# Two layers on one core: layer one's first sequences and weights prepared in layer zero's last iteration

### Which function is being tuned?

```python
x = L0_attn_hidden_states                      # 8 x 256 x 256
xn = _layernorm(x)
s = _L0_attn_ref(xn, ...)   # qkv = silu(xn @ Wqkv); linear attention with decay, 32 heads of 64;
                            # attn = rmsnorm(attn over 2048) * norm_w; (sigmoid(xn @ Wg) * attn) @ Wo
g = _silu(_L0_ffn_ref(xn, ...))   # per-token int8 quantisation, one 256 x 256 product, fp16
x = x + s * g
xn = _layernorm(x)
s = _L1_attn_ref(xn, ...)   # causal softmax attention, 16 heads of 16
g = _silu(_L1_ffn_ref(xn, ...))   # 8 experts, top 2, and a shared expert, hidden 128
x = x + s * g
```

### What does the change do?

Sequences 0 to 3 (tiles 0 to 7, in two groups of four tiles) are brought through root, branch and addition in the last iteration of layer zero. Group 0 also gets moments, power and centring there, and its two sequences are turned and split at layer zero's end; the branch and the centred values are written over `acc` in place. The layer one weights `wqkv` are split in the same iteration, by ScalarE and GpSimd. The int8 layer's last part moves behind the last gates. Filler products fall from 10 to 4 in layer zero's end, and the 7 ahead of layer one's first projection go. In layer one, sequences 2 and 3 begin at their moments, 4 to 7 at their branch, and a turn of the loop now turns the sequence two ahead. The split tokens keep one place in both layers, so the places of several tiles in SBUF shift; declarations and renamed waits are left out below.

```diff
@@ -97,14 +98,17 @@
...
+        with nc.sbuf_tensor("wqkv_hi", [P, CH, QKVR], F32R) as wqkv_hi, \
+                nc.sbuf_tensor("wqkv_lo", [P, CH, QKVR], F32R) as wqkv_lo:
+            pass
         with ExitStack() as layer0:
             def sb(name, shape, dt):
                 return layer0.enter_context(nc.sbuf_tensor(name, shape, dt))
 
+            decay = sb("decay", [P, HEADS0, 2 * P], F32)
...
@@ -493,17 +502,46 @@
                         add_squares(t - 1, (s - 1) % BODY)
                     if s in (1, 2):
                         split_out_weights(2 * it + s - 1, s - 1)
-                    if last and s == BODY - 1:
-                        first_sequence()
-
-            def first_sequence():
-
-                pool.wait_ge(ms_first_done, 1)
-                pool.tensor_tensor(rms_first[:], ms_first[:], half[:, 0:BT], ALU.pow).then_inc(rms_first_done, 1)
-                pool.wait_ge(branch_first_done, 1)
-                pool.tensor_tensor(x[:, 0:BT, :], x[:, 0:BT, :], xn[:, 0:BT, :], ALU.add).then_inc(x1_first_done, 1)
-                pool.wait_ge(moment_step, 2 * GT + 2 + 2 * BT)
-                pool.tensor_tensor(rstd1[:, 0:BT], var[:, 0:BT], half[:, 0:BT], ALU.pow).then_inc(rstd_first_done, 1)
+                    if last and s == 4:
+                        first_roots(0)
+                        split_qkv(0)
+                    if last and s == 5:
+                        split_qkv(1)
+                        first_add(0)
+                    if last and s == 6:
+                        first_roots(1)
+                        first_power()
+                    if last and s == 7:
+                        first_centre()
+                        first_add(1)
+
+            def first_roots(g):
+
+                pool.wait_ge(ms_first_done, g + 1)
+                m = slice(GT * g, GT * g + GT)
+                pool.tensor_tensor(rms_first[:, m], ms_first[:, m], half[:, 0:GT], ALU.pow).then_inc(rms_first_done, 1)
+
+            def split_qkv(v):
+                pool.wait_ge(wqkv_high, v + 1)
+                part = slice(v * 2 * HID, QKVR if v else 2 * HID)
+                pool.tensor_tensor(wqkv_lo[:, :, part], wqkv[:, :, part], wqkv_hi[:, :, part].bitcast(F32),
+                                   ALU.subtract).then_inc(wqkv_split, 1)
+
+            def first_add(g):
+                pool.wait_ge(branch_first_done, g + 1)
+                m = slice(GT * g, GT * g + GT)
+                pool.tensor_tensor(x[:, m, :], x[:, m, :], acc[:, m, :], ALU.add).then_inc(x1_first_done, 1)
+
+            def first_power():
+                pool.wait_ge(moment_step, 2 * GT + 2 + 2 * GT)
+                pool.tensor_tensor(rstd1[:, 0:GT], var[:], half[:, 0:GT], ALU.pow).then_inc(rstd_first_done, 1)
+
+            def first_centre():
+
+                pool.wait_ge(rstd_first_done, 1)
+                for m in range(GT):
+                    pool.tensor_scalar(acc[:, m, :], x[:, m, :], mv1[:, m, 0:1], rstd1[:, m:m + 1],
+                                       ALU.subtract, ALU.mult).then_inc(first_centred, 1)
 
             pool.wait_ge(cleared, 16)
             pool.wait_ge(moment_step, 2 * GT + 1)
...
@@ -612,6 +650,19 @@
                         high_x(2 * s + 1)
                     if more and s % 2:
                         values(t + 1, s + 1)
+                    if last and s in (3, 4):
+                        high_qkv(s - 3)
+
+            def high_qkv(v):
+
+                act.wait_ge(wqkv_in, 16)
+                part = slice(v * 2 * HID, QKVR if v else 2 * HID)
+                act.activation(wqkv_hi[:, :, part], wqkv[:, :, part], ACT.Copy).then_inc(wqkv_high, 1)
+
+            def first_high_x(b):
+                act.wait_ge(first_turned, b + 1)
+                act.activation(xn_hi[:, :, b * SEQ:(b + 1) * SEQ],
+                               bank[1 + 2 * b][:].rearrange("p (c n) -> p c n", c=CH), ACT.Copy).then_inc(first_high, 1)
 
...
@@ -623,6 +674,8 @@
             steps(STEPS // BODY - 1, True)
             square(STEPS - 1, BODY - 1)
             high_gated(STEPS - 1, BODY - 1)
+            for b in range(2):
+                first_high_x(b)
 
         @block.vector
         def _(dve):
...
@@ -751,36 +804,35 @@
                                              ALU.subtract, ALU.mult)
                 last.then_inc(xn_done, 1)
 
-            def first_squares():
-
-                dve.wait_ge(squares_summed, BT)
-                dve.tensor_scalar(ms_first[:], bank[1][:, 0:BT * WIDE:WIDE], 1.0 / (HEADS0 * D0), 1e-5, ALU.mult, ALU.add)\
-                    .then_inc(ms_first_done, 1)
-
-            def first_branch():
-
-                dve.wait_ge(acc_done, 2 * (STEPS - BODY + 2))
-                dve.wait_ge(rms_first_done, 1)
-                for m in range(BT):
-                    last = dve.scalar_tensor_tensor(xn[:, m, :], acc[:, m, :], rms_first[:, m:m + 1], g16[:, m, :],
+            def first_squares(g):
+
+                dve.wait_ge(squares_summed, GT * (g + 1))
+                dve.tensor_scalar(ms_first[:, GT * g:GT * g + GT], bank[SCORE[3]][:, 3 * P:3 * P + GT * WIDE:WIDE],
+                                  1.0 / (HEADS0 * D0), 1e-5, ALU.mult, ALU.add).then_inc(ms_first_done, 1)
+
+            def first_branch(g):
+
+                dve.wait_ge(rms_first_done, g + 1)
+                for m in range(GT * g, GT * g + GT):
+                    last = dve.scalar_tensor_tensor(acc[:, m, :], acc[:, m, :], rms_first[:, m:m + 1], g16[:, m, :],
                                                     ALU.mult, ALU.mult)
                 last.then_inc(branch_first_done, 1)
 
             def first_moments():
                 dve.wait_ge(x1_first_done, 1)
-                for m in range(BT):
+                for m in range(GT):
                     dve.bn_stats(stats[:, m, :], x[:, m, :]).then_inc(moment_step, 1)
-                dve.wait_ge(moment_step, 2 * GT + 1 + BT)
-                for m in range(BT):
+                dve.wait_ge(moment_step, 2 * GT + 1 + GT)
+                for m in range(GT):
                     dve.bn_aggr(mv1[:, m, :], stats[:, m, :]).then_inc(moment_step, 1)
-                dve.wait_ge(moment_step, 2 * GT + 1 + 2 * BT)
-                dve.tensor_scalar(var[:, 0:BT], mv1[:, 0:BT, 1], 1e-5, None, ALU.add).then_inc(moment_step, 1)
-
-            def first_centre():
-                dve.wait_ge(rstd_first_done, 1)
-                for m in range(BT):
-                    dve.tensor_scalar(xn1[:, m, :], x[:, m, :], mv1[:, m, 0:1], rstd1[:, m:m + 1],
-                                      ALU.subtract, ALU.mult)
+                dve.wait_ge(moment_step, 2 * GT + 1 + 2 * GT)
+                dve.tensor_scalar(var[:], mv1[:, 0:GT, 1], 1e-5, None, ALU.add).then_inc(moment_step, 1)
+
+            def first_low_x(b):
+                dve.wait_ge(first_high, b + 1)
+                c = slice(b * SEQ, (b + 1) * SEQ)
+                dve.tensor_tensor(xn_lo[:, :, c], bank[1 + 2 * b][:].rearrange("p (c n) -> p c n", c=CH),
+                                  xn_hi[:, :, c].bitcast(F32), ALU.subtract)
 
             def low_x(i):
                 dve.wait_ge(x_high, i + 1)
...
@@ -799,29 +851,33 @@
 
                         dve.wait_ge(sums_cleared, 1)
                         dve.wait_ge(tables_masked, 1)
-                    if not more:
-                        first_squares()
                     if s or not first:
                         gates(t - 1, (s - 1) % BODY)
                     for j in range(4):
+                        if last and s in (4, 6) and j == 3:
+                            dve.wait_ge(scored, 4 * t + 4)
+                            first_squares(s // 2 - 2)
                         decays(t, j, 2 * it + s % 2)
                     if late(it, s):
                         low_x(2 * s)
                     if more:
                         low_queries(t + 1)
+                    else:
+                        first_branch(1)
                     if s >= 2 or not first:
                         accumulate(t - 2, (s - 2) % BODY, 0)
                     if more:
                         low_keys(t + 1)
-                    if not more:
-                        first_branch()
                     if s >= 2 or not first:
                         accumulate(t - 2, (s - 2) % BODY, 1)
-                    if not more:
-                        first_moments()
                     if late(it, s):
                         low_x(2 * s + 1)
-                    int8_layer(it, s)
+                    if more:
+                        int8_layer(it, s)
+                    if last and s == 5:
+                        first_branch(0)
+                    if last and s == 6:
+                        first_moments()
                     if s == BODY - 1 and not last:
                         for i in range(2):
                             out_weights(2 * it + 2 + i, i, it + 1)
@@ -836,9 +892,11 @@
                 steps(it)
             steps(STEPS // BODY - 1, True)
```

(207 more changed lines are left out.)

38 lines of the change are left out of this document (6 added, 32 removed).

### What did one profiled run look like?

One profiled execution on the slowest core, in us unless ns is written; L12 is line 12 of the kernel. 1 busy time (PEld: TensorE's weight loads), 2 busy tenths in 40 slices (PEclk: granted clock), 3 DMA queues, 4 the chain that ended last, 5 costly groups with the idle time before them and its releaser, 6 DMA issues. The chain is left out here.

```text
span 1057.1 us, 23015 instructions
## 1 busy us (share of the span) xinstructions
PE 989.7 (94%) x8013; PEld 828.7 (78%) x8013; DVE 687.3 (65%) x1601; ACT 558.1 (53%) x1316; POOL 413.1 (39%) x420
## 2 busy tenths in 40 slices
PE   4999999999999999999999999978789889989897
PEld 3888888888888888888888888767666688876665
DVE  6867566656656665664665665667687635558877
ACT  7545445545545545554544555334558835566553
POOL 6424234233323323332431422377535620016652
PEclk9999999999999999999999999977989989999989
DMA  6500100100100100100100000020101235533220
GB/s 209 213 1 1 51 1 2 50 0 0 50 0 0 50 0 0 50 0 0 50 0 0 0 2 1 1 81 1 60 16 60 80 97 172 161 112 87 86 87 24
DMA packets 29037, 49.07 MB, mean 46 GB/s; under 512 B 3293, under 2 KB 23773, under 8 KB 28893
## 3 DMA queue, kind: packets, MB, share of 16 engines
q1 hardware_dynamic: 25899, 39.81, 11.4%
q0 software_dynamic: 3072, 8.39, 2.5%
HBM read 34.43 MB, written 18.87 MB: 50 GB/s over the span
## 5 line engine op out<-in xcount | busy, mean ns | idle before, releaser
L474 POOL TENSOR_TENSOR gated_lo<-gated,gated_hi 128x512 fp32r<-128x512 f32 x64 | 82.9, 1295 | 357.8 <-ACT gated_hi L579 357.8
L660 DVE SCALAR_TENSOR_TENSOR gated<-th,two 128x512 f32<-128x512 f32 x64 | 43.9, 687 | 128.1 <-ACT sq L584 123.7
L670 DVE TENSOR_TENSOR acc<-bank,acc 128x512 f32<-128x512 f32 x128 | 88.0, 689 | 42.3 <-PE bank L990 42.3
L854 PE MATMUL bank<-xn_hi,w_hi 128*128 128x512 f32 x254 | 106.7, 420 | 1.0 <-ACT q L534 1.0
L640 DVE TENSOR_TENSOR aw<-two,decay 128x256 f32<-128x256 f32 x256 | 105.7, 413 | 0.0
L854 PE MATMUL bank<-xn_lo,w_hi 128*128 128x512 f32 x254 | 100.1, 394 | 0.0
L854 PE MATMUL bank<-xn_hi,w_lo 128*128 128x512 f32 x254 | 99.4, 391 | 0.0
L943 PE MATMUL two<-aw,v 128*64 128x256 f32 (+1 forms) x1024 | 97.3, 332 | 0.0
L647 DVE TENSOR_TENSOR q_lo<-q,q_hi 128x512 fp32r<-128x512 f32 x64 | 52.0, 813 | 65.1 <-ACT q_hi L538 65.0
L943 PEld LDWEIGHTS two<-aw,v 128*64 128x64 f32 x1024 | 63.4, 136 | 26.9 <-issue 0.2
L1989 ACT ACTIVATE prob<-two,nmax 128x256 f32<-128x256 f32 x128 | 61.0, 476 | 43.0 <-DVE nmax L1656 42.8
(11 more groups left out here) (282 smaller groups left out, 2949.1 us busy)
## 6 DMA issues: line engine op xcount, KB each, us to landing
w_stage<-in_w SPq DMA_DIRECT2D x16, 640.5 KB, 4.9
parts<-xs SPq DMA_DIRECT2D x28, 256.0 KB, 2.2
wqkv<-rows SPq DMA_DIRECT2D x20, 256.0 KB, 2.8
raw<-in_w SPq DMA_DIRECT2D x4, 768.0 KB, 4.5
x<-in_x SPq DMA_DIRECT2D x4, 512.0 KB, 6.0
yg<-parts SPq DMA_DIRECT2D x8, 256.0 KB, 2.7
out<-xo SPq DMA_DIRECT2D x7, 256.0 KB, 2.2
wqkv<-in_wqkv SPq DMA_DIRECT2D x1, 776.0 KB, 9.6
```

What stands on the lines that cost most here:

```text
L474: pool.tensor_tensor(gated_lo[:, s % 2, :], gated[:], gated_hi[:, s % 2, :].bitcast(F32), ALU.subtract).then_inc(gated_split, 1)
L670: dve.tensor_tensor(part, out[:], part, ALU.add).then_inc(acc_done, 1)
L854: last = pe.matmul(out, a[:, i, c, cols], b[:, c, toks], start=(c == 0 and a is w_hi and b is xn_hi), stop=(c == CH - 1 and a is w_lo))
```

### What were the times without the change?

| what | number |
|---|---|
| time, median of 3 runs | 1060.67 us |
| time of the profiled execution | 1058.96 us |
| span of the profile | 1057.1 us |
| busy: TensorE, VectorE, ScalarE, GpSimd | 989.7, 687.3, 558.1, 413.1 us |
| 660 to 680 us: TensorE busy, granted clock | 20.00 us, 1.00 |
| 680 to 700 us: TensorE busy, granted clock | 17.58 us, 0.83 |
| 700 to 720 us: TensorE busy, granted clock | 12.58 us, 0.72 |
| 720 to 740 us: TensorE busy, granted clock | 17.47 us, 0.86 |

### What was predicted before the run?

The prediction took GpSimd to bound the first stretch of layer one. From 1060.7 us it took 12 and added 1.5, giving 1050.2; perhaps 1 us more from TensorE's clock made 1049 us, range 1045 to 1056.

### What happened to the run time?

The edit saved 0.77% of the run time.

The changed kernel takes 1053.37 us, a median of 19 runs (1050.15 to 1059.58), against 1061.69 us before (19 runs, 1059.65 to 1067.48). The ratio is 0.9923 with a 95% interval of 0.9909 to 0.9938, so the change is worth about 8.2 us. The seam in what follows is the start of layer one, and the last centring is GpSimd's centring of sequence 7. Each trace shows one launch, with the scatter of that launch in it.

A forecast was written before the change was run, and what follows sets the result against it.

The forecast's parts named there:

- GpSimd sets the pace behind the seam: First stretch of layer one: GpSimd, not TensorE, sets the pace; adding, power and centring one sequence repeats every 6.03 us.
- GpSimd is done 14 us earlier: First stretch of layer one: GpSimd's last centring ends at 731 us, against 745.4 before.
- TensorE can use 12 of them: Layer one's first stretch: TensorE's own work per round is near 5 us, so only 12 of 14 us count.
- The first projection 2.4 us earlier, inside these 12: Start of layer one: first projection moves from 693.9 to 691.5 us, already counted in the 12 us gain.
- Layer zero ends 1 us later, and 0.5 for TensorE: Layer zero's end: added GpSimd centring and adding make it 1 us longer; weights' copies may cost TensorE 0.5 us.
- TensorE's clock gives back 1 us: Behind the seam: TensorE's clock, fallen to 0.72 and 0.86, stays higher as idle time shrinks, perhaps 1 us more gained.

### Why was the prediction right in direction and range, and its gain of 12 us came out as 8?

The main cause is shown for the first stretch of layer one: it is paced by GpSimd, and the change takes GpSimd's work out of it. GpSimd is busy 32.7 us instead of 44.2 from the seam between the layers to its last centring, and that centring ends 40.54 us behind the seam instead of 54.98. Of these 14.4 us, 4.2 are left behind in the last turns of the loop and 3.0 are paid ahead of the seam: 14.4 - 4.2 - 3.0 = 7.2 us at the end of sequence 0. By the medians the whole launch gains about 8.2 us (1061.69 to 1053.37 us, ratio 0.9923, 0.9909 to 0.9938). The forecast was 1049 us with a range of 1045 to 1056.

That 7.2 and 8.2 lie so close is in part chance. The two traces differ by 1.9 us at the end (1058.96 and 1056.99 us): the one of before is faster than each of the 19 timed runs of its kernel, the other is slower than all but two of the 19 of its kernel. Both traces have the same mean granted clock of TensorE, 0.976. The timed runs have not: it is 0.972 in the median of 17 further runs of the kernel before and 0.979 in that of the 19 of the changed one.

- **GpSimd sets the pace behind the seam: right.** Its shortest rounds of adding, power and centring were 6.03 us before and are 5.84 after (711.29 to 717.13). Three more additions of 1.0 us each in them put off the last centring by 3.0 us, counted from the power of sequence 4. Cutting the centring of sequences 4 to 7 down to one channel brought it 6.3 us forward.
- **GpSimd is done 14 us earlier: right.** It measured 14.4, counted from the seam. The forecast had 40 us from the seam to the last centring's end, and 40.54 were measured. It said that sequences 0 and 1 leave this stretch, but 0 had no centring there before either; its sum goes over what is left and does not suffer from that.
- **TensorE can use 12 of them: the step that failed.** It used 10.3 (62.00 to 51.74 us behind the seam). The forecast put a price of 5 us on a turn of TensorE, but not this: the loop now turns the tokens of the sequence two ahead, so three copies of probabilities follow the last centring instead of two, and 11.2 us pass from it to the last of them, against 7.0. This reading rests on the order in the code and the count of copies; no kernel that turns only one ahead was run. With the centring of sequences 4 to 7 cut, four copies and 15.3 us followed the last centring, and the last copy came only 2.2 us earlier. So what is taken from GpSimd soon stops counting.
- **The first projection 2.4 us earlier, inside these 12: half right.** The projection follows the seam at once (0.04 us, before 3.55). What that is worth by itself is not shown. With the weights split behind the seam again, the first scores came 2.9 us later and the kernel took 1055.2 us against 1053.4, whose intervals overlap. But GpSimd's first power behind the seam also came 2.25 us later there, and TensorE had its full clock where the trace of the changed kernel has the half. In the changed kernel the scores wait for constants that VectorE makes from biases which land at 696.5, 3.3 us behind the seam.
- **Layer zero ends 1 us later, and 0.5 for TensorE: mis-sized.** It ends 3.0 us later, counted from GpSimd's split at 646 us, the last point that both kernels share (46.77 instead of 43.74). The 0.5 us for the copies of the weights were nothing: with the weights split behind the seam it is 46.78. The mechanism was right, GpSimd's centring and adding ahead of its last split, at 5.31 and 2.36 us where 5 and 2.5 were forecast. But they began only at 681.5: the split of the step before came at 679.03 instead of 676.49, because VectorE now takes the moments of four tiles (1.95 us) ahead of that step's gate, and TensorE sums squares inside the steps (1.08 us each time). The last split came at 689.12, and 686.5 was forecast. With the addition of 2.36 us moved behind the seam, the seam came 1.5 us earlier and the last centring 2.45 us later, counted from it; with the centring there cut to one channel, 3.06 us shorter, the seam came 1.5 us earlier as well.
- **TensorE's clock gives back 1 us: not settled, and perhaps too small.** In the pair of traces the granted clock was 0.83 in 680 to 700 us before and 0.87 after, 0.72 and 0.79 in 700 to 720, 0.86 and 0.83 in 720 to 740. It fell to half 5 us behind the seam, where the first scores took 1.65 us and not 0.92. But the mean clock of the whole launch rose from 0.972 to 0.979 in the medians of the timed runs, and among the 19 runs of the changed kernel 0.001 more goes with 0.8 us less (0.974 at 1059.57 us, 0.980 at 1050.35). By this an estimate from these runs puts 5 to 6 of the 8.2 us beside the higher clock. Whether the change raises the clock by cutting waits, or how much of the gain would be left without it, no run here shows.

The windows of the kernel after, with busy time of TensorE, its weight loads, VectorE, ScalarE and GpSimd, then the granted clock, the share of DMA and GB/s:

```profile
679.00:685.00 6.00, 2.62 (x24) 2.12 (x25) 6.00 (x14) 1.09 (x3) 5.96 (x5) 0.97 0.00 0
685.00:690.00 5.00, 4.70 (x25) 3.79 (x25) 3.29 (x6) 1.81 (x3) 5.00 (x4) 0.70 0.00 0
690.00:698.00 8.00, 5.61 (x44) 5.32 (x44) 4.74 (x18) 1.53 (x3) 6.18 (x13) 1.00 0.28 62
698.00:703.00 5.00, 4.42 (x22) 4.05 (x22) 2.30 (x8) 2.09 (x9) 4.90 (x6) 0.53 0.94 327
703.00:708.00 5.00, 4.70 (x24) 3.94 (x24) 3.50 (x8) 2.34 (x11) 4.92 (x9) 0.50 0.00 0
708.00:713.00 5.00, 5.00 (x42) 4.68 (x42) 4.93 (x14) 2.97 (x15) 1.95 (x3) 0.95 0.02 3
```

TensorE was busy 2.6 of 6 us ahead of the first fall, with waits of 1.5 and 1.9 us, and 5.6 of 8 us ahead of the second. These are the two levels, 1.2 and 2.4 GHz, that the Trainium skill names in "TensorE: Matmul & The Clock Gate", section "What's actually happening"; the stretch at 0.50 and that at 1.00 agree with it. In the kernel with three more additions, whose layer zero and head are the same, TensorE had not fallen there: the clock was 1.00 in 690 to 700 us and the first scores took 0.92 us.

What stays open: for the kernel before there is one trace, and its own scatter is not known. In three traces of the changed layer zero the distance from the split at 646 us to the seam is 46.75 to 46.77 us, so the 3.0 us there are the change. How the gain at the end of sequence 0 becomes the gain of the whole launch is not shown. Why the clock falls where it does in one run and not in another was not tried either.

### What carries over to other kernels?

Work taken out of a paced stretch pays only as far as the next limit, so look for what follows the last piece of the pacing engine: here 4.2 of 14.4 us stayed behind, with one more turn of the loop behind the last centring. Work moved ahead of a barrier is free only in the gaps of the engine that takes it. In the last step before the barrier GpSimd had no gap, and an addition of 2.4 us cost 1.5 there, and 2.45 behind it. And count from the last point that two kernels share: that took the scatter of the seam from 1.1 us to 0.02.

### What was not expected of the hardware?

VectorE's instructions with fp32 or fp16 inputs from SBUF took far longer beside certain GpSimd instructions. The same four products of branch and gate took 1.66 us at 662.72, with GpSimd idle, and 2.82 us at 680.33, where GpSimd's addition of squares ran until 681.5. In the kernel without centring in layer zero a VectorE instruction of 0.41 us took 1.67 us beside GpSimd's 128x1024 addition, until 0.3 us behind its end, and one of 0.43 took 1.37, until 0.3 us behind the end of the split. The timeline of VectorE in the changed kernel:

```profile
662.72 1.66 DVE L817 SCALAR_TENSOR_TENSOR acc<-acc,rms_first,g 128x256 f32<-128x256 f32 x4
...
680.33 2.82 DVE L817 SCALAR_TENSOR_TENSOR acc<-acc,rms_first,g 128x256 f32<-128x256 f32 x4
...
684.87 0.41 DVE L780 TENSOR_SCALAR xn_late<-xq 128x512 f16<-128x512 f32 x1
```

The Trainium skill states in "SBUF — State Buffer", section "Who interferes with whom", that VectorE with two SBUF inputs, or in a 2-port mode, and a GpSimd instruction that reads SBUF exclude each other for the whole instruction. The ends named above agree with it. Beside GpSimd's centring, which also reads SBUF, the trace does not: from 681.5 us the rest of the four products ran in the 1.6 us that they take by themselves, and the int8 instruction with two SBUF inputs at 685.32 took 0.43 us, while the centrings ran from 681.53 to 686.84. The first centring alone took 1.64 us, the others 1.2.

Second, GpSimd's centring has a large fixed part: 128x256 took 1.2 to 1.3 us (5.31 for four, 2.43 for two), and 128x1 took 0.56 (2.25 for four) or 0.36 (0.73 for two). Cutting the data by 256 took away only 58% of the time in the one place and 70% in the other.
